# A small language-model tower on eight cores: the experts' up-projections in plain float32 on two 64-row halves of the array

## The chip, the cores and the metric

The kernel runs on the 8 cores of one Trainium2 chip. Each core takes two of the sixteen sequences and works alone; nothing is exchanged. The time is that of the slowest core, in microseconds (us) of the device. Its engines are TensorE (PE; its weight loads are listed apart as PEld), VectorE (DVE), ScalarE (ACT), GpSimd (POOL) and SyncE (SP). Each works through its own list of instructions strictly in the order written, and waits on semaphores.

## The reference, cut to what matters

The tower takes 16 sequences of 256 tokens and carries a residual stream `h` of 64 features:

```python
h = tokens(x)                                   # embedding, a 64-wide linear layer
h = h + retention(layernorm(h))                 # phases, cumulative memory, output
h = h + experts_gelu(layernorm(h))              # first mixture of experts
h = h + four_layers(layernorm(h))               # linear attention + feed-forward, x4
h = h + experts_relu(h_normed)                  # second mixture of experts

# a mixture: E = 8 experts, hidden width 256, the best 2 of 8 count for a token
scores = x @ Wg + bg                            # gate
w = softmax of the best two, 0 elsewhere
for e in range(8):
    y = act((x * g[e] + b[e]) @ W1[e] + b1[e])  # up: 64 -> 256 (g, b only in the first)
    out += w[:, e] * (y @ W2[e] + b2[e])        # down: 256 -> 64
```

Every expert is computed for every token, and the weight `w` is zero for six of the eight. All tensors are float32.

## The kernel before, in words

**Layout.** A core holds its 2 x 256 tokens in two ways. As rows, a tile `j` (0 or 1) has 128 tokens on the partitions and 2 x 64 columns: the 64 features of sequence 0, then those of sequence 1. Turned by TensorE, the features of the two sequences lie on partitions 0 to 63 and 64 to 127. `NS` = 2 is the number of sequences, `NJ` = 2 that of the tiles, `E` = 8 that of the experts and `HC` = 2 that of the 128-wide chunks of the hidden width. `m` is 0 for the first mixture and 1 for the second.

**The order of the whole** is: tables and embedding, retention, mixture 0, four layers, mixture 1. The order on each engine is written out by hand. Between the parts `keep_warm(n)` (L964) issues n matmuls of 128x512 bf16 whose result nobody reads.

**The operand of the experts.** `norm` (L677) writes the normalised tile `Xe`. `operand` on VectorE (L698) splits it: L702 rounds it into the upper part, L706 subtracts to get the lower part, both in `Xhl` in the rounded format fp32r. TensorE turns them (L1071), four fp32r matmuls with upper and lower part of one sequence side by side on the 128 rows of the array. ScalarE (L548, L551) and VectorE (L717) copy the result to `SA`, which so holds, on 128 partitions, 64 features of upper parts and 64 of lower parts for all 512 tokens.

**The weights.** For mixture 0 ScalarE multiplies W1 by the layer norm's gain and rounds it (`upper`, L471), VectorE makes the lower part (`lower`, L742, spread over five places). For mixture 1 VectorE does both (`split_weights`, L855), between its steps in mixture 0.

**Up.** `up(e)` (L1090) computes each 128-wide chunk of the hidden layer with two fp32r matmuls over 512 columns (L1097): weights' upper parts times operand, then weights' lower parts times operand, summed in one PSUM bank. One expert takes two banks, and the banks of expert e are those of expert e-2: `up(e)` waits until ScalarE has read them (`up_read`).

**Hidden.** `hidden(e)` on ScalarE (L512) applies Gelu or ReLU with the bias, 128x512 for each chunk (L518), and writes `Hd`, of which there are `HBUFS` = 3.

**Down.** `down(e)` (L1102) multiplies by W2 in plain float32: four matmuls of 256 columns (L1109) whose stationary part is 64 columns wide, sequence 0 to partitions 0 to 63 and sequence 1 to 64 to 127 of the result. A plain float32 matmul leaves two weight loads and two matmul records in the trace.

**The gate and its weights.** `gate` (L1078) multiplies `SA` by the gate's weights. `routes` on VectorE (L793) finds the best two, takes a tanh from ScalarE (L527), and writes the eight weights of each token, split in two parts (`chl`, L829 and L831). `turn_weights` (L1113) turns them, ScalarE copies them to `CT` (L530), and `spread(k)` (L1121) broadcasts the weights of experts 2k and 2k+1 over the 128 partitions. ScalarE copies each pair from PSUM to `Wb` in `weights_out(k)` (L521, L523). `weigh` (L834) adds the bias and multiplies by `Wb`, `gather` (L849) sums up.

**The two written orders that meet.** On TensorE, after the gate (L1133 to L1143): up 0, up 1, up 2, down 0, turn_weights; then for e from 3 to 7: up(e), spread(e-3) where e-3 is below 4, down(e-2); then down 6. The sum follows (`back`, L1148, down 7, L1152, L1158). On ScalarE (L525 to L537): hidden 0, tanh, hidden 1, copy of CT, hidden 2; then for e from 3 to 7: weights_out(e-3) where e-3 is below 4, hidden(e), and in mixture 0 for e = 3 and 4 `gain` (L502), which scales a weight of the layers.

Of the kernel before, what the change touches and what calls it, by code (L numbers as in the profile page):

```python
# [34 lines left out]
AHEAD = 2  # L35
HBUFS = 3
# [51 lines left out]
def lm_tower(nc, a, out):  # L88
    ctx = ExitStack()
    with ctx:  # L90
# [19 lines left out]
        Xhl = sb("Xhl", [P, NJ, NS, 2, D])  # L110
        XT = sb("XT", [P, W])
        SA = sb("SA", [P, NS, NJ, P])
# [25 lines left out]
        w1h = [sb(f"w1h{m}", [P, E, HID]) for m in range(2)]  # L138
        w1l = [sb(f"w1l{m}", [P, E, HID]) for m in range(2)]
# [8 lines left out]
        gws = sb("gws", [P, 2, 2, E])  # L148
# [58 lines left out]
        w1h_ready, gw_ready = sem("w1h_ready"), sem("gw_ready")  # L207
        w1_split = [sem(f"w1_split{m}") for m in range(2)]
# [12 lines left out]
        xe_ready, hi_ready, ratio_ready = sem("xe_ready"), sem("hi_ready"), sem("ratio_ready")  # L221
        op_ready = [sem(f"op_ready{j}") for j in range(NJ)]
# [56 lines left out]
        def operand_ps():  # L279
            return PS[:, 0, 0:NS * P]  # L280

        def late_operand_ps(s):

            return PS[:, 1 + s, 0:P]
# [24 lines left out]
        def up_bank(e, c):  # L309
            return PS[:, 2 * (e % 2) + c, :]  # L310
# [4 lines left out]
        gate_ps, ct_ps, wb_ps = PS[:, 4, 0:NG * 2 * E], PS[0:2 * KP, 4, 0:W], PS[:, 7, :]  # L315
# [127 lines left out]
        def _(act):  # L443
# [27 lines left out]
            def upper(experts):  # L471
                for e in experts:
                    ac.activation(w1h[0][:, e, :].bitcast(F32R), w1r[0][:, e, :], ACT.Copy,
                                  scale=lng[:, e:e + 1]).then_inc(w1h_ready, 1)
# [70 lines left out]
            def operand_out(m):  # L545

                act.wait_ge(sa_made[0], m + 1)
                ac.copy(SA[:, :, 0, :].bitcast(F32R),  # L548
                        operand_ps().rearrange("p (s t) -> p s t", s=NS)).then_inc(sa_read[0], 1)
                act.wait_ge(sa_made[1], NS * m + 1)  # L550
                ac.copy(SA[:, 0, 1, :].bitcast(F32R), late_operand_ps(0)).then_inc(sa_read[1], 1)  # L551

# [35 lines left out]
        def _(dve):  # L588
# [109 lines left out]
            def operand(m):  # L698

                def upper(j):  # L700
                    dve.wait_ge(xe_ready, NJ * m + j + 1)
                    ve.tensor_copy(Xhl[:, j, :, 0, :].bitcast(F32R), cols(tile(Xe, j))).then_inc(hi_ready, 1)  # L702

                def lower(j):
                    dve.wait_ge(hi_ready, NJ * m + j + 1)
                    ve.tensor_tensor(Xhl[:, j, :, 1, :].bitcast(F32R), cols(tile(Xe, j)), Xhl[:, j, :, 0, :],  # L706
                                     ALU.subtract).then_inc(op_ready[j], 1)

                again = None if m else 1
                norm(("moe", m), 0, Xe, xe_ready, again)  # L710
                upper(0)
                lower(0)
                norm(("moe", m), 1, Xe, xe_ready, again)
                upper(1)
                lower(1)
                dve.wait_ge(sa_made[1], NS * (m + 1))
                ve.tensor_copy(SA[:, 1, 1, :].bitcast(F32R), late_operand_ps(1)).then_inc(sa_read[1], 1)  # L717
# [24 lines left out]
            def lower(experts):  # L742

                for e in experts:
                    dve.wait_ge(w1h_ready, e + 1)
                    ve.scalar_tensor_tensor(w1l[0][:, e, :].bitcast(F32R), w1r[0][:, e, :], lng[:, e:e + 1],
                                            w1h[0][:, e, :], ALU.mult, ALU.subtract).then_inc(w1_split[0], 1)


# [3 lines left out]
            step(ve.tensor_copy(gws[:, :, 0, :].bitcast(F32R), gw))  # L753
            step.settle()
            ve.tensor_tensor(gws[:, :, 1, :].bitcast(F32R), gw, gws[:, :, 0, :], ALU.subtract).then_inc(gw_ready, 1)
            lower(range(0, 3))
            lower(range(3, 4))
# [14 lines left out]
            lower(range(4, 6))  # L772

# [19 lines left out]
            def routes(m):  # L793
# [3 lines left out]
                scores = t1  # L797
                step(ve.tensor_reduce(t1, gate_ps.rearrange("p (g w e) -> p g e w", g=NG, w=2), AX_X, ALU.add))
                step.settle()
                if m == 0:  # L800
                    dve.wait_ge(ratio_ready, 1)
                    scores = t2
                    step(ve.tensor_tensor(t2, t1, wide(ratio[:, 0, :], NG, E), ALU.mult))
                    step.settle()
# [50 lines left out]
            def split_weights(e):  # L855

                dve.wait_ge(w1_in[1], NS * 16)
                step(ve.tensor_copy(w1h[1][:, e, :].bitcast(F32R), w1r[1][:, e, :]))
                step.settle()
                ve.tensor_tensor(w1l[1][:, e, :].bitcast(F32R), w1r[1][:, e, :], w1h[1][:, e, :],  # L860
                                 ALU.subtract).then_inc(w1_split[1], 1)

            def experts(m):

                routes(m)
                if m == 0:
                    for e in range(AHEAD):
                        split_weights(e)
                for e in range(E):
                    if m == 0 and e + AHEAD < E:  # L870
                        split_weights(e + AHEAD)
# [3 lines left out]
                    if m == 0 and e < 2:  # L875
                        lower(range(E - 2 + e, E - 1 + e))
# [83 lines left out]
        def _(pe):  # L960
# [104 lines left out]
            def operand(m):  # L1065

                for j in range(NJ):
                    pe.wait_ge(op_ready[j], m + 1)
                    for s in range(NS):
                        dst = late_operand_ps(s) if j else operand_ps()[:, s * P:(s + 1) * P]  # L1070
                        ins = te.matmul(dst, Xhl[:, j, s, :, :].rearrange("p k d -> p (k d)").bitcast(F32R),  # L1071
                                        identr[:, :].bitcast(F32R), start=True, stop=True)
                        if j:
                            ins.then_inc(sa_made[1], 1)
                    if j == 0:
                        ins.then_inc(sa_made[0], 1)

            def gate(m):  # L1078
                pe.wait_ge(gw_ready, 1)
                for j in range(NJ):  # L1080
                    pe.wait_ge(sa_read[j], NS * (m + 1) if j else m + 1)
                    for s in range(NS):
                        c = (j * NS + s) * 2 * E
                        ins = te.matmul(gate_ps[:, c:c + 2 * E], SA[:, s, j, :].bitcast(F32R),
                                        gws[:, m, :, :].rearrange("p w e -> p (w e)").bitcast(F32R), start=True,
                                        stop=True)
                ins.then_inc(gate_made, 1)

            def experts(m):
                def up(e):  # L1090
                    i = m * E + e
                    for c in range(HC):
                        if e >= 2:
                            pe.wait_ge(up_read, HC * (i - 2) + c + 1)
                        pe.wait_ge(w1_split[m], e + 1)
                        for k, w in enumerate((w1h, w1l)):
                            ins = te.matmul(up_bank(e, c), w[m][:, e, c * P:(c + 1) * P].bitcast(F32R),  # L1097
                                            SA[:, :, :, :].rearrange("p s j t -> p (s j t)").bitcast(F32R),
                                            start=(k == 0), stop=(k == 1))
                        ins.then_inc(up_made, 1)  # L1100
# [244 lines left out]
```

## Time and profile before

| what | value |
|---|---|
| median of 3 runs | 144.04 us (143.54 to 144.45) |
| the profiled execution, its time | 144.0 us |
| its span on the slowest core (core 5), first to last instruction | 142.1 us |
| spans of the eight cores | 138.0 to 142.1 us |
| TensorE matmul busy | 126.3 us (89%), 727 records |
| VectorE busy | 84.2 us (59%) |
| ScalarE busy | 70.5 us (50%) |
| GpSimd busy | 33.9 us (24%) |
| TensorE's share of the chain that ended last | 63% |

How to read it: the profile is one execution. Its own time is 1.9 us more than the span of its slowest core, and is the median of the runs within 0.1 us. Positions are in us from the start of the span of core 5. Busy times of TensorE are modelled ends of pipelined matmuls and overlap each other; the distance between starts says more. "x8" behind a group is its number of records.

### The profile page before, as it was taken

How to read it: one execution, taken by the hardware profiler on the slowest of the kernel's cores; microseconds unless marked ns; L12 is line 12 of the kernel's file. 1: busy time of each engine (PE TensorE's matmuls, PEld its weight loads, DVE VectorE, ACT ScalarE, POOL GpSimd, SP SyncE). 2: the span in 40 equal slices, each digit the busy share in tenths (PEclk: the TensorE clock that was granted, in tenths of full speed). 3: DMA queues.
4: the chain of work that ended last, by engine and by line, in shares of the span. 5: the costliest groups of instructions: out<-in, count | busy, mean ns of one | idle time of the engine just before them, and what ended most of it. 6: DMA issues, size and time to landing. Idle time of an engine off the chain costs nothing.

```text
span 142.1 us, 2221 instructions; the slowest of 8 cores (138.0 to 142.1 us)
## 1 busy us (share of the span) xinstructions
PE 126.3 (89%) x727; PEld 85.5 (60%) x727; DVE 84.2 (59%) x342; ACT 70.5 (50%) x142; POOL 33.9 (24%) x61
## 2 busy tenths in 40 slices
PE   5379989999999999998899889978997999999990
PEld 2046446476655555685778577848774967555660
DVE  6052527976799857677466736773677277154360
ACT  3010098994269873183364245525461526675800
POOL 7911340033990000450330123021303030000000
PEclk9999999999999999999999999999999999999997
DMA  3999999982000000000000000000000000000001
GB/s 61 168 226 192 221 417 258 205 161 61 2 0 2 0 0 5 0 2 0 0 5 0 0 0 0 5 0 0 0 2 0 5 0 0 0 0 0 0 0 42
DMA packets 2251, 7.25 MB, mean 51 GB/s; under 512 B 544, under 2 KB 800, under 8 KB 1728
## 3 DMA queue, kind: packets, MB, share of 16 engines
q1 hardware_dynamic: 1904, 6.71, 20.3%
q10 hardware_dynamic: 336, 0.40, 1.4%
q8 instruction: 6, 0.10, 0.3%
q14 instruction: 5, 0.04, 0.1%
HBM read 6.97 MB, written 0.13 MB: 50 GB/s over the span
## 4 chain that ended last, share of the span: by engine, by line
PE 63%; DVE 18%; DMA 6%; ACT 6%; issue 3%; ACTq 0%
PE PS L1109 10%; PE PS L1097 10%; DMA pp_i<-in_itok 6%; PE PS L1254 5%; PE PS L967 4%; PE PS L997 4%; DVE mom L651 3%; PE PS L1261 3%; PE PS L989 3%; PE PS L1127 2%; PE PS L1227 2%; PE PS L1194 2%; DVE var L665 2%; DVE Cen L666 2%; ACT Ek L562 2%
## 5 line engine op out<-in xcount | busy, mean ns | idle before, releaser
L413 POOL TENSOR_TENSOR rt<-var,power 128x2 f32<-128x2 f32 x28 | 19.1, 694 | 75.5 <-DVE var L665 45.6
L518 ACT ACTIVATE Hd<-PS,moev 128x512 f32<-128x512 f32 x32 | 20.1, 688 | 2.4 <-PE PS L1097 2.4
L967 PE MATMUL PS<-warm 128*128 128x512 bf16 x63 | 19.7, 459 | 1.5 <-DVE warm L591 1.5
L1109 PE MATMUL PS<-Hd,w2m 128*64 128x256 f32 x128 | 16.9, 390 | 0.0
L651 DVE BATCH_NORM_STATS2 mom<-PS 128x6 f32<-128x128 f32 x22 | 6.5, 296 | 12.6 <-PE PS L1261 9.5
L1097 PE MATMUL PS<-SA,w1h 128*128 128x512 f32 x32 | 13.8, 431 | 0.0
L1097 PE MATMUL PS<-SA,w1l 128*128 128x512 f32 x32 | 12.7, 395 | 0.0
L967 PEld LDWEIGHTS PS<-warm 128*128 128x128 bf16 x63 | 6.6, 112 | 9.3 <-issue 4.5
L1109 PEld LDWEIGHTS PS<-Hd,w2m 128*64 128x64 f32 x128 | 7.9, 136 | 5.4 <-ACT Hd L518 1.5
L846 DVE SCALAR_TENSOR_TENSOR Tmp<-PS,moev,Wb 128x256 f32<-128x256 f32 x12 | 5.8, 483 | 8.2 <-PE PS L1109 8.2
L454 ACT COPY XT<-PS 128x128 f32<-128x128 f32 x9 | 2.4, 266 | 15.5 <-PE PS L997 15.4
L576 ACT ACTIVATE Hd<-PS,lvecs 128x256 f32<-128x256 f32 x16 | 7.0, 474 | 3.5 <-PE PS L1254 3.5
L1097 PEld LDWEIGHTS PS<-SA,w1h 128*128 128x128 f32 x32 | 6.0, 188 | 4.0 <-issue 3.1
L997 PE MATMUL PS<-ident,Xn 128*128 128x128 f32 x20 | 6.3, 333 | 2.2 <-DVE Xn L686 1.9
L1254 PE MATMUL PS<-XT,f_g 128*128 128x128 f32 x64 | 7.8, 275 | 0.0
L997 PEld LDWEIGHTS PS<-ident,Xn 128*128 128x128 f32 x20 | 2.9, 148 | 8.1 <-DVE Xn L686 6.8
L1261 PE MATMUL PS<-f,Hd 128*128 128x64 f32 x64 | 7.6, 272 | 0.0
L1254 PEld LDWEIGHTS PS<-XT,f_g 128*128 128x128 f32 x64 | 7.5, 192 | 0.0
L1261 PEld LDWEIGHTS PS<-f,Hd 128*128 128x128 f32 x64 | 7.5, 192 | 0.0
L686 DVE SCALAR_TENSOR_TENSOR Xn<-Cen,rt 128x128 f32<-128x128 f32 x20 | 5.9, 293 | 2.6 <-POOL rt L413 2.1
L1097 PEld LDWEIGHTS PS<-SA,w1l 128*128 128x128 f32 x32 | 6.0, 189 | 0.9
L523 ACT COPY Wb<-PS 128x512 f32<-128x512 f32 x8 | 4.7, 586 | 3.7 <-PE PS L1127 3.7
(222 smaller groups left out, 247.1 us busy)
## 6 DMA issues: line engine op xcount, KB each, us to landing
w1r<-in_w1e SPq DMA_DIRECT2D x4, 512.0 KB, 17.0
w2m<-in_w2e SPq DMA_DIRECT2D x2, 512.0 KB, 18.7
bd<-in_bd SPq DMA_DIRECT2D x1, 1024.0 KB, 14.9
f<-in_f SPq DMA_DIRECT2D x1, 1024.0 KB, 16.0
wa<-in_wa SPq DMA_DIRECT2D x1, 386.5 KB, 10.2
early<-in_early SPq DMA_DIRECT2D x1, 349.0 KB, 6.5
tok_i<-in_x ACTq DMA_DIRECT2D x1, 256.0 KB, 7.3
f<-in_f SPq DMA_DIRECT2D x1, 256.0 KB, 16.8
```

The lines of the kernel that those rows point to most:

```text
L413: gp.tensor_tensor(rt[:, slot, c], var[:, slot, c], power[:, c], ALU.pow).then_inc(done[j], 1)
L518: ac.activation(Hd[:, i % HBUFS, c, :], up_bank(e, c), ACT.Gelu if m == 0 else ACT.Relu, bias=b1a[:, m, e, c:c + 1]).then_inc(up_read, 1)
L576: ac.activation(Hd[:, j, c, 0:W], fup_ps(j, c), ACT.Gelu, bias=lvecs[:, l, 4 + c:5 + c]).then_inc(fup_read, 1)
L651: ve.bn_stats(mom[:, NS * j:NS * (j + 1), :].rearrange("p s k -> p (s k)"), srcs[j].rearrange("p (s d) -> p d s", s=NS)).then_inc(moments[ ...
L686: ve.scalar_tensor_tensor(cols(tile(dst, j)), cols(tile(Cen, j)), factor, wide(r, NS), ALU.mult, ALU.mult).then_inc(done, 1)
L846: ve.scalar_tensor_tensor(dst, down_slot(e), b2c[:, m, e:e + 1], Wb[:, e, :], ALU.add, ALU.mult).then_inc(down_read, 1)
L967: te.matmul(junk_ps, warm[:, 0:P], warm[:, :], start=True, stop=True)
L997: te.transpose(turned(j), tile(Xn, j), ident[:, :]).then_inc(xt_made[j], 1)
L1097: ins = te.matmul(up_bank(e, c), w[m][:, e, c * P:(c + 1) * P].bitcast(F32R), SA[:, :, :, :].rearrange("p s j t -> p (s j t)").bitcast(F32 ...
L1109: ins = te.matmul(down_slot(e)[s * D:(s + 1) * D, :], w2m[m][:, e, c * D:(c + 1) * D], Hd[:, i % HBUFS, c, s * S:(s + 1) * S], start=(c == ...
L1254: ins = te.matmul(fup_ps(j, c)[:, s * P:(s + 1) * P], f1_g[:, l, s, c * P:(c + 1) * P], tile(XT, j), start=True, stop=True)
L1261: ins = te.matmul(fdown_ps(j)[:, s * D:(s + 1) * D], Hd[:, j, c, s * P:(s + 1) * P], f2[:, l, c * D:(c + 1) * D], start=False, stop=(s == ...
```

## The change

The experts' up-projections no longer work on upper and lower parts. `SA` becomes the turned tile itself, with sequence 0 on partitions 0 to 63 and sequence 1 on 64 to 127. `up(e)` issues, for each chunk, two plain float32 matmuls: one for each sequence, 64 rows, 128 columns of weights, 256 tokens, with the result of sequence s in bank s of the expert's pair. The splitting on VectorE (`lower`, `split_weights`, `upper` and `lower` of `operand`) goes away, the first mixture's weights are scaled once by ScalarE, and the gate works on plain float32 with its weights twice on the diagonal (`gwd`). `hidden(e)` waits for the whole of `up(e)` and reads half of both banks for each chunk. `HBUFS` goes from 3 to 5. On ScalarE hidden 2 moves ahead of the copy of CT. On TensorE the order becomes: up 0, up 1, up 2, down 0, up 3, turn_weights, down 1, up 4; then for e from 2 to 6: spread(e-2) where e-2 is below 4, up(e+3) where that is below 8, down(e).

```diff
-AHEAD = 2
-HBUFS = 3
+HBUFS = 5
...
-        def up_bank(e, c):
-            return PS[:, 2 * (e % 2) + c, :]
+        def up_bank(e, s):
+            return PS[:, 2 * (e % 2) + s, :]
+
+        def up_half(e, c):
+
+            return PS[:, 2 * (e % 2):2 * (e % 2) + NS, c * S:(c + 1) * S]
...
             def experts(m):
                 def hidden(e):
+                    i = m * E + e
+                    act.wait_ge(up_made, i + 1)
+                    if i >= HBUFS:
+                        act.wait_ge(down_made, i - HBUFS + 1)
                     for c in range(HC):
-                        i = m * E + e
-                        act.wait_ge(up_made, HC * i + c + 1)
-                        if i >= HBUFS:
-                            act.wait_ge(down_made, i - HBUFS + 1)
-                        ac.activation(Hd[:, i % HBUFS, c, :], up_bank(e, c), ACT.Gelu if m == 0 else ACT.Relu,
+                        ac.activation(Hd[:, i % HBUFS, c, :].rearrange("p (s t) -> p s t", s=NS), up_half(e, c),
+                                      ACT.Gelu if m == 0 else ACT.Relu,
                                       bias=b1a[:, m, e, c:c + 1]).then_inc(up_read, 1)
...
                 hidden(1)
+                hidden(2)
                 act.wait_ge(ct_made, m + 1)
                 ac.copy(CT[:, :].bitcast(F32R), ct_ps).then_inc(ct_read, 1)
-                hidden(2)
                 for e in range(3, E):
                     if e - 3 < E // 2:
                         weights_out(e - 3)
...
             def operand(m):
 
-                def upper(j):
-                    dve.wait_ge(xe_ready, NJ * m + j + 1)
-                    ve.tensor_copy(Xhl[:, j, :, 0, :].bitcast(F32R), cols(tile(Xe, j))).then_inc(hi_ready, 1)
-
-                def lower(j):
-                    dve.wait_ge(hi_ready, NJ * m + j + 1)
-                    ve.tensor_tensor(Xhl[:, j, :, 1, :].bitcast(F32R), cols(tile(Xe, j)), Xhl[:, j, :, 0, :],
-                                     ALU.subtract).then_inc(op_ready[j], 1)
...
-                dve.wait_ge(sa_made[1], NS * (m + 1))
-                ve.tensor_copy(SA[:, 1, 1, :].bitcast(F32R), late_operand_ps(1)).then_inc(sa_read[1], 1)
+                dve.wait_ge(sa_made[1], m + 1)
+                ve.tensor_copy(tile(SA, 1), operand_ps(1)).then_inc(sa_read[1], 1)
...
             def operand(m):
 
                 for j in range(NJ):
-                    pe.wait_ge(op_ready[j], m + 1)
-                    for s in range(NS):
-                        dst = late_operand_ps(s) if j else operand_ps()[:, s * P:(s + 1) * P]
-                        ins = te.matmul(dst, Xhl[:, j, s, :, :].rearrange("p k d -> p (k d)").bitcast(F32R),
-                                        identr[:, :].bitcast(F32R), start=True, stop=True)
...
+                    pe.wait_ge(xe_ready, NJ * m + j + 1)
+                    te.transpose(operand_ps(j), tile(Xe, j), ident[:, :]).then_inc(sa_made[j], 1)
...
             def experts(m):
                 def up(e):
                     i = m * E + e
+                    if e >= 2:
+                        pe.wait_ge(up_read, HC * (i - 1))
+                    if m == 0:
+                        pe.wait_ge(w1g_ready, e + 1)
+                    else:
+                        pe.wait_ge(w1_in[1], NS * 16)
+                    w = w1r[1] if m else w1g
                     for c in range(HC):
-                        if e >= 2:
-                            pe.wait_ge(up_read, HC * (i - 2) + c + 1)
-                        pe.wait_ge(w1_split[m], e + 1)
-                        for k, w in enumerate((w1h, w1l)):
-                            ins = te.matmul(up_bank(e, c), w[m][:, e, c * P:(c + 1) * P].bitcast(F32R),
-                                            SA[:, :, :, :].rearrange("p s j t -> p (s j t)").bitcast(F32R),
-                                            start=(k == 0), stop=(k == 1))
-                        ins.then_inc(up_made, 1)
+                        for s in range(NS):
+                            hs = slice(s * D, (s + 1) * D)
+                            ins = te.matmul(up_bank(e, s)[:, c * S:(c + 1) * S], w[hs, e, c * P:(c + 1) * P], SA[hs, :],
+                                            start=True, stop=True)
+                    ins.then_inc(up_made, 1)
...
                 up(2)
                 down(0)
+                up(3)
                 turn_weights()
-                for e in range(3, E):
-                    up(e)
-                    if e - 3 < E // 2:
-                        spread(e - 3)
-                    down(e - 2)
-                down(E - 2)
+                down(1)
+                up(4)
+                for e in range(2, E - 1):
+                    if e - 2 < E // 2:
+                        spread(e - 2)
+                    if e + 3 < E:
+                        up(e + 3)
+                    down(e)
```

## Rows read from the trace of the kernel before

**Rows 1.** The page: busy time of the engines.

```profile
PE 126.3 (89%) x727; PEld 85.5 (60%) x727; DVE 84.2 (59%) x342; ACT 70.5 (50%) x142; POOL 33.9 (24%) x61
```

**Rows 2.** The chain that ended last, second mixture: start us, us, what.

```profile
118.23 2.90 PE PS L1097 x12
121.13 1.01 PE PS L1109 x8
...
125.94 0.43 PE PS L1127 x2
126.37 1.01 PE PS L1109 x8
127.38 1.13 PE PS L1097 x4
128.51 0.42 PE PS L1127 x2
...
133.64 1.88 PE PS L1109 x16
135.52 0.64 PE PS L1148 x4
...
138.46 0.02 issue
```

**Rows 3.** Timeline, one turn of the loop in the second mixture.

```profile
125.87 0.50 PE L1127 MATMUL PS<-CT,sel 32*128 32x256 f32 x2
...
126.30 1.08 PE L1109 MATMUL PS<-Hd,w2m 128*64 128x256 f32 x8
126.40 0.59 ACT L523 COPY Wb<-PS 128x512 f32<-128x512 f32 x1 [0.81 <-PE PS L1127]
126.89 1.27 ACT L518 ACTIVATE Hd<-PS,moev 128x512 f32<-128x512 f32 x2
127.31 0.19 PEld L1097 LDWEIGHTS PS<-SA,w1h 128*128 128x128 f32 x1 [0.39 <-issue]
```

**Rows 4.** Timeline, first matmul of the up-projections in either mixture.

```profile
37.89 0.48 PE L1097 MATMUL PS<-SA,w1h 128*128 128x512 f32 x1
...
118.09 0.48 PE L1097 MATMUL PS<-SA,w1h 128*128 128x512 f32 x1
```

**Rows 5.** The chain: idle-keeping matmuls (L967) early and late, float32 records on 64 rows (L1027).

```profile
15.43 4.38 PE PS L967 x10
...
30.56 1.82 PE PS L1027 x8
...
58.56 0.86 PE PS L967 x4
```

**Rows 6.** The chain ahead of the second mixture: its operand.

```profile
116.10 0.30 DVE Xe L686
...
117.02 0.45 PE PS L1071 x2
...
117.84 0.39 PE PS L1084 x2
```

**Rows 7.** Timeline of layer 0: a tile turned in plain float32.

```profile
60.41 0.29 DVE L686 SCALAR_TENSOR_TENSOR Xn<-Cen,rt 128x128 f32<-128x128 f32 x1 [0.36 <-POOL rt L413]
...
60.77 0.32 PE L997 MATMUL PS<-ident,Xn 128*128 128x128 f32 x1
...
61.20 0.29 DVE L693 COPY XT<-PS 128x128 f32<-128x128 f32 x1 [0.49 <-PE PS L997]
```

**Rows 8.** Core 4, stretches: busy us of PE, PEld, DVE, ACT, POOL; clock.

```profile
5.40:8.80 3.40, 1.70 (x11) 0.97 (x11) 2.94 (x8) 0.41 (x3) 2.90 (x3) 1.00 0.93 231
8.80:19.00 10.20, 9.31 (x26) 5.24 (x26) 3.52 (x19) 3.55 (x10) 3.38 (x6) 0.50 1.01 320
```

**Rows 9.** PE's waits: us in total, times, longest; core 4, then core 5.

```profile
PE PS L973 <- DVE ppR L627: 2.0, 1, 2.0
...
PE PS L997 <- DVE Xn L686: 1.9, 4, 0.5
```

More of the change, by code:

```diff
@@ L109, in lm_tower @@
         Xe = sb("Xe", [P, W])
[L110 removed]
         XT = sb("XT", [P, W])
[L112 removed]
+        SA = sb("SA", [P, W])
         mom = sb("mom", [P, NG, 3])
@@ L137, in lm_tower @@
         w1r = [sb(f"w1r{m}", [P, E, HID]) for m in range(2)]
-        w1h = [sb(f"w1h{m}", [P, E, HID]) for m in range(2)]
-        w1l = [sb(f"w1l{m}", [P, E, HID]) for m in range(2)]
+        w1g = sb("w1g", [P, E, HID])
         w2m = [sb(f"w2m{m}", [P, E, P]) for m in range(2)]
@@ L147, in lm_tower @@
         b1_rows = sb("b1_rows", [E, HID])
-        gws = sb("gws", [P, 2, 2, E])
+        gwd = sb("gwd", [P, 2, NS * E])
         Hd = sb("Hd", [P, HBUFS, HC, TOK])
@@ L206, in lm_tower @@
         ident_ready, sel_ready = sem("ident_ready"), sem("sel_ready")
-        w1h_ready, gw_ready = sem("w1h_ready"), sem("gw_ready")
-        w1_split = [sem(f"w1_split{m}") for m in range(2)]
+        w1g_ready, gw_zero, gw_ready = sem("w1g_ready"), sem("gw_zero"), sem("gw_ready")
         tab_lhs_ready, tab_made, tab_ready, hot_ready = (
@@ L220, in lm_tower @@
                                            for name in ("guarded", "guarded_again", "root", "root_again"))
-        xe_ready, hi_ready, ratio_ready = sem("xe_ready"), sem("hi_ready"), sem("ratio_ready")
-        op_ready = [sem(f"op_ready{j}") for j in range(NJ)]
+        xe_ready, ratio_ready = sem("xe_ready"), sem("ratio_ready")
         sa_made = [sem(f"sa_made{j}") for j in range(NJ)]
@@ L277, in turned, with operand_ps @@
             return PS[:, j, 0:P]
[L279 to L284, printed above, removed]
+        def operand_ps(j):
+            return PS[:, j, 0:P]
         junk_ps = PS[:, 7, :]
@@ L472, in upper @@
                 for e in experts:
-                    ac.activation(w1h[0][:, e, :].bitcast(F32R), w1r[0][:, e, :], ACT.Copy,
-                                  scale=lng[:, e:e + 1]).then_inc(w1h_ready, 1)
+                    ac.activation(w1g[:, e, :], w1r[0][:, e, :], ACT.Copy, scale=lng[:, e:e + 1]).then_inc(
+                        w1g_ready, 1)
             upper(range(0, 5))
@@ L547, in operand_out @@
                 act.wait_ge(sa_made[0], m + 1)
[L548 to L551, printed above, removed]
+                ac.copy(tile(SA, 0), operand_ps(0)).then_inc(sa_read[0], 1)
             keep(("moe", 0), o0_ps, [h1_ready] * NJ)
@@ L740, in _ @@
             turned_out(LN_EMB)
[L742 to L747, printed above, removed]
             dve.wait_ge(moev_in, 16)
@@ L752, in _ @@
             step(ve.tensor_copy(identr[:, :].bitcast(F32R), ident[:, :]))
-            step(ve.tensor_copy(gws[:, :, 0, :].bitcast(F32R), gw))
+            ve.memset(gwd[:, :, :], 0.0).then_inc(gw_zero, 1)
+            dve.wait_ge(gw_zero, 1)
+            for s in range(NS):
+                hs = slice(s * D, (s + 1) * D)
+                ve.tensor_copy(gwd[hs, :, s * E:(s + 1) * E], gw[hs, :, :]).then_inc(gw_ready, 1)
             step.settle()
-            ve.tensor_tensor(gws[:, :, 1, :].bitcast(F32R), gw, gws[:, :, 0, :], ALU.subtract).then_inc(gw_ready, 1)
-            lower(range(0, 3))
-            lower(range(3, 4))
             for s in range(NS):
@@ L771, in _ @@
             ve.tensor_tensor(cols(Vt[:, :]), cols(v0_ps), row(rows0[:, 0:D], NG), ALU.add).then_inc(v0_read, 1)
-            lower(range(4, 6))
             dve.wait_ge(consts_ready, 1)
@@ L853, in gather @@
                 ve.tensor_tensor(Acc[:, :], Acc[:, :], Tmp[:, e % 2, :], ALU.add).then_inc(acc_done, 1)
[L855 to L861, printed above, removed]
             def experts(m):
                 routes(m)
-                if m == 0:
-                    for e in range(AHEAD):
-                        split_weights(e)
                 for e in range(E):
-                    if m == 0 and e + AHEAD < E:
-                        split_weights(e + AHEAD)
                     weigh(m, e)
@@ L874, in experts @@
                         gather(m, e)
-                    if m == 0 and e < 2:
-                        lower(range(E - 2 + e, E - 1 + e))
             measure(("moe", 0), [o0_ps(j) for j in range(NJ)], None, o0_made, 1)
@@ L1067, in operand @@
                 for j in range(NJ):
-                    pe.wait_ge(op_ready[j], m + 1)
-                    for s in range(NS):
-                        dst = late_operand_ps(s) if j else operand_ps()[:, s * P:(s + 1) * P]
-                        ins = te.matmul(dst, Xhl[:, j, s, :, :].rearrange("p k d -> p (k d)").bitcast(F32R),
-                                        identr[:, :].bitcast(F32R), start=True, stop=True)
[L1073 to L1076, printed above, removed]
+                    pe.wait_ge(xe_ready, NJ * m + j + 1)
+                    te.transpose(operand_ps(j), tile(Xe, j), ident[:, :]).then_inc(sa_made[j], 1)
             def gate(m):
-                pe.wait_ge(gw_ready, 1)
+                pe.wait_ge(gw_ready, NS)
                 for j in range(NJ):
[L1081 to L1086, printed above, removed]
+                    pe.wait_ge(sa_read[j], m + 1)
+                    ins = te.matmul(gate_ps[:, j * NS * E:(j + 1) * NS * E], tile(SA, j), gwd[:, m, :], start=True,
+                                    stop=True)
                 ins.then_inc(gate_made, 1)
@@ L1091, in up @@
                     i = m * E + e
-                    for c in range(HC):
-                        if e >= 2:
-                            pe.wait_ge(up_read, HC * (i - 2) + c + 1)
-                        pe.wait_ge(w1_split[m], e + 1)
-                        for k, w in enumerate((w1h, w1l)):
-                            ins = te.matmul(up_bank(e, c), w[m][:, e, c * P:(c + 1) * P].bitcast(F32R),
-                                            SA[:, :, :, :].rearrange("p s j t -> p (s j t)").bitcast(F32R),
-                                            start=(k == 0), stop=(k == 1))
-                        ins.then_inc(up_made, 1)
+                    if e >= 2:
[5 more added lines that the diff above has]
+                    w = w1r[1] if m else w1g
+                    for c in range(HC):
+                        for s in range(NS):
+                            hs = slice(s * D, (s + 1) * D)
+                            ins = te.matmul(up_bank(e, s)[:, c * S:(c + 1) * S], w[hs, e, c * P:(c + 1) * P], SA[hs, :],
+                                            start=True, stop=True)
+                    ins.then_inc(up_made, 1)
                 def down(e):
```

12 lines of the change are left out of this document (3 added, 9 removed).

## The prediction

> **What bounds the kernel now.** I read the page first: TensorE has 89% busy time, ScalarE 50%, VectorE 59% [rows 1]. Then the chain that ended last, in the second mixture. The reader is to see that it is TensorE without a break from the first up-projection to the end: 12 records of L1097 in 2.90 us, then turns of one up-projection (1.13), one spread (0.43) and one down-projection (1.01), 2.57 us a turn, from 125.94 to 128.51 [rows 2]. Then the timeline of such a turn [rows 3], for what ScalarE does beside it: it waits 0.81 us for the spread, copies Wb from 126.40, does the hidden pair from 126.89 to 128.16, and waits again. Nothing on TensorE waits for it, because up(e) needs only hidden(e-2), finished a turn earlier. The two mixtures last 58.56 - 37.89 = 20.7 us and 138.46 - 118.09 = 20.4 us from their first up-projection to their last matmul [rows 2, 4, 5]. So a gain must come from TensorE's work, and a loss can come from a wait that the new order puts into its list.
>
> **The price of an up-projection.** Inside a run of one kind it costs 2.90 / 3 = 0.97 us now, and 1.13 with the change of array shape at its edges [rows 2]. New: four float32 matmuls of 256 columns, eight records. The nearest rows are the down-projections: also eight float32 records of 256 columns, in pairs on two halves of the array, there halves of columns. Two of them take 1.88 us and one takes 1.01 [rows 2], so one without an edge takes 0.87 and an edge costs 0.14. The upper bound is float32 records on 64 rows all on the same half: eight in 1.82 us [rows 5]. I take 0.87 without an edge, as the row halves go to different banks as the column halves go to different partitions; with edges 1.05, since the first load has 128 columns instead of 64 and is exposed (between 1.01 and 1.13, where edges cost 0.14 and 0.16). The lower bound is 0.87 in all places. By itself this saves 0.08 to 0.1 us on each of 16, 1.5 us in all. The count of edges doesn't change: 19 changes of array shape in a mixture by either order.
>
> The Trainium skill, page "TensorE: Matmul & The Clock Gate", Part 3 (Measured speedup vs the span model), reports 3.07x for four row tiles, not 4x. By that (0.77 of the full gain) the up-projection would take 1.13 instead of 0.87. The rows show no such loss for column halves: eight records in 0.87, half of the 1.82 of one half alone. I keep the rows, and weigh the loss under rival B.
>
> **The operand.** Now the last tile goes Xe (116.10), two steps of splitting, turning (117.02), copy, gate (117.84): 1.74 us [rows 6]. In layer 0 a tile in plain float32 takes 0.36 from Xn to the turning and 0.43 to the copy, which takes 0.29 [rows 7]; with 0.05 to the gate, 1.13. This saves 0.6 in mixture 1. In mixture 0 the tile stands behind the warming matmuls, and I take 0.5. Bounds: nothing, where something else is as late, and 0.8. Sum: 1.1 us off the path.
>
> **What is hidden anyway.** The splitting of weights on VectorE (0.7 us an expert in mixture 0) runs beside TensorE's bound loop, and ScalarE scales the weights of mixture 0 as before. Taking these away: 0. The reduction that the gate loses (0.26) is off the path too, since turn_weights now stands behind up 3. The two gains of ScalarE (0.73 each) fall in its waits. ScalarE's pair may cost a little more with two banks in one read; I take 0 and at most 0.05 a pair.
>
> **The order, which decides.** On ScalarE weights_out(e-3) still stands ahead of hidden(e). On TensorE spread(e-2) now stands directly ahead of up(e+3), which must have hidden(e+1) behind it, since the banks of e+3 are those of e+1. But hidden(e+1) stands behind weights_out(e-2), and that waits for this very spread(e-2). So for up 5, 6 and 7 (spreads 0, 1, 2) TensorE issues the spread and then waits for ScalarE to do the copy and the whole pair, although the input of the pair has been ready for a long time. Behind the waiting up(e+3) stand down(e) and the next spread, and for these wait VectorE and ScalarE. The five Hd buffers change nothing in it: the banks are still two pairs. One turn becomes a ring, priced by [rows 3]:
> - spread's start to Wb copy: 126.40 - 125.87 = 0.53
> - Wb copy to hidden: 126.89 - 126.40 = 0.49
> - hidden pair: 1.27
> - to the waiting TensorE: 0.05
> - up 1.05, down 1.01
> Sum 4.40 us instead of 2.57. TensorE is idle about 2.0 of these.
>
> **One mixture, walked through** (0 is the first up-projection's start). Hidden 0 now waits for all eight records: 1.2, and ends at 2.45. Up 2 needs its banks and starts at 2.5, not at 1.9. Then up 2 0.97 (3.5), down 0 1.01 (4.5), up 3 1.05 (5.55), turn_weights 0.24 (5.8), down 1 1.01 (6.8), up 4 1.05 (7.85). Three ring turns of 4.40: spread 3 at 21.05. Down 6 needs hidden 6, which is behind the copy for spread 3: 0.53 + 0.49 + 1.27 + 0.05 = 2.34, so 23.4. Then down 6 1.01, L1148 0.64 [rows 2], down 7 1.01, and twice 0.64 for L1152 and L1158: 27.35. That is 6.95 more than the 20.4 of mixture 1 and 6.65 more than the 20.7 of mixture 0.
>
> **Sum.** 144.0 of the profiled execution + 6.95 + 6.65 - 1.1 = 156.5 us. The up-projections' own saving is inside the walk. The median of the runs is 144.04, so the same number holds for it.
>
> **Rivals.**
> A. The clock falls. TensorE is granted 2.4 GHz through both mixtures: warming matmuls of 512 columns come at 0.86 / 4 = 0.215 us there, and at 0.438 in the first 20 us [rows 5], where they run at 1.2 GHz. On core 4 the granted clock is full from 5.4 to 8.8 us and then half for 10.2 us [rows 8], after TensorE had waited 2.0 us in one piece [rows 9] and then done short work. In the layers the longest such wait is 0.5 us [rows 9], and the clock held. The ring's waits of 2.0 us lie in between, but half of each turn is dense work, unlike there. If it falls, up, down and spread (some 2.0 us of streaming in a turn) take twice as long: 2.0 us a turn, for one or two turns or for a whole phase and its tail. That is 4 to 16 us on top: 160 to 172, typically 163.
> B. The halves overlap not at all or only partly. Against it is [rows 2], for it that no row has two row halves at work. Some seven up-projections of a mixture are on the path (up 0, 2, 3, 4 and the ring's three), so 14 x (1.82 - 0.87) = 13.3: 169.8. Half of that loss gives 163.2; anything between 156.5 and 169.8 is possible. By the Trainium skill's figure above (same page and section) it would be 14 x 0.26 = 3.6 us, an estimate: 160.1.
> C. TensorE stays the bound. For it: ScalarE is half idle, and there are five Hd buffers. It decides if hidden(e+1) gets done ahead of the spread's copy; then no ring exists, only the later up 2 (0.6 a mixture) stands against the savings: 144.0 - 1.1 - 1.5 + 1.2 = 142.6, and down to 141.4 without that wait. Against it: the order of both lists is as written, and an engine doesn't overtake.
> D. The change does less than it says: the saving at the operand doesn't come, 157.6. This is inside the forecast's range.
>
> **Chances.** Forecast with D 0.68, its own range 154.5 to 158.5 (up-projection 0.97 to 1.13 with edges gives -1 to +1, operand 0 to 1.3, pair +0.5). A 0.13. B 0.14, a third of it above 166. C 0.05. The range from 151 to 166 holds the forecast and the milder part of A and B, and leaves out C, the worst of A and of B, 0.15 or so in all. Faster by over 1% (about what a measurement of this kernel can tell from no change) needs C at its better end: 0.03. Within 1%: 0.02. Slower: 0.95.
>
> **What would show it right or wrong.** In the profile after: (1) a chain in both mixtures that alternates between spread, Wb copy, hidden pair, up, down, with turns of 4.4 us; wrong if the turns are near 2.6. (2) TensorE's longest waits on ScalarE's hidden, three of 2.0 us and one of about 1 us in each mixture; (3) ScalarE's wait for the spread 2.7 us instead of 0.8. (4) Eight records of an up-projection within 0.9 us in pairs of starts; rival B if within 1.8. (5) A granted clock of 1.0 from 20 to 150 us; rival A if a stretch at half follows the first of the waits. (6) The gate 0.6 us sooner after Xe in mixture 1. The layers between must take what they took, some 56 us. The forecast is wrong as a whole if hidden(e+1) starts ahead of spread(e-2).

## The result and the profile after

The changed kernel takes 166.13 us (median of 10 runs, 164.06 to 166.98), against 143.62 us (10 runs, 142.88 to 146.34) of the kernel before measured beside it: a ratio of 1.149 with an interval of 1.143 to 1.156. It is slower by 22 us. Some executions of every kernel here, the kernel before included, have a lower granted clock on some cores and run longer; the ratios leave them out. The forecast was 156.5 us in a range of 151 to 166. The median lies 0.1 us above that range; as a ratio to the kernel before, 1.149 is just within it (166 / 144.04 = 1.152), and the forecast itself was 1.087. The direction is the forecast's, and so is the greater part of the loss. 8 to 9 us of the 22 are those of rival A, the clock, which had been given a chance of 0.13.

The profiled execution took 165.27 us with a span of 163.6 us, on core 7. The page of after, busy times:

```profile
PE 137.7 (84%) x787; PEld 89.8 (55%) x787; DVE 74.3 (45%) x309; ACT 70.0 (43%) x140; POOL 33.8 (21%) x61
...
PEclk9999999999987655999999999999999999555589
```

VectorE has 10 us less to do, as the splits are gone, and the kernel is slower all the same. TensorE has 11 us more busy time, though the same matmuls at full clock take 125.4 us (e2 below), less than the 126.3 before. The second line (granted clock, in tenths, in 40 slices of the span) says why: it falls in two places, and these are the two mixtures. The same by stretches of core 7 (columns: stretch, its length, busy us of PE, PEld, DVE, ACT, POOL, granted clock, DMA share, GB/s):

```profile
47.60:51.00 3.40, 3.40 (x18) 1.56 (x14) 0.00 (x0) 0.08 (x1) 0.00 (x0) 0.50 0.00 0
51.00:54.40 3.40, 1.56 (x12) 0.97 (x13) 0.91 (x2) 2.36 (x4) 0.00 (x0) 1.00 0.02 5
54.40:64.60 10.20, 8.36 (x36) 4.20 (x32) 1.82 (x4) 3.08 (x6) 0.00 (x0) 0.50 0.00 0
64.60:139.80 75.20, 67.02 (x463) 50.52 (x461) 42.90 (x183) 34.10 (x71) 14.29 (x21) 1.00 0.00 1
139.80:156.80 17.00, 13.31 (x54) 6.65 (x50) 2.73 (x6) 5.13 (x9) 0.00 (x0) 0.50 0.00 1
```

Half of the 2.4 GHz, that is 1.2 GHz, for 13.6 us in the first mixture and for 17 us in the second; full in the layers between. All eight cores have such stretches in both mixtures, at different places.

The chain that ended last on core 7, second mixture (start, us, what), which answers to [rows 2]:

```profile
130.68 1.13 PE PS L1046 x8
...
136.21 0.44 PE PS L1075 x2
...
137.15 1.28 ACT Hd L513 x2
138.48 1.13 PE PS L1046 x8
139.61 1.72 PE PS L1057 x8
141.33 0.74 PE PS L1075 x2
...
142.57 1.28 ACT Hd L513 x2
143.89 2.08 PE PS L1046 x8
145.97 1.90 PE PS L1057 x8
147.88 0.74 PE PS L1075 x2
```

(L1046 is now up, L1057 down, L1075 spread, L513 hidden, L519 the copy to Wb.) Where [rows 2] had TensorE alone, the chain now alternates: spread, copy, hidden pair, up, down, spread. The turn from 141.33 to 147.88 takes 6.55 us. The turn before it shows the clock's fall in its middle: up 1.13, as at full clock, and the down behind it 1.72 instead of 1.01. A turn wholly at full clock stands in the trace of core 5, first mixture:

```profile
46.46 0.44 PE PS L1075 x2
...
46.92 0.59 ACT Wb L519
47.51 1.18 ACT Hd L513 x2
...
48.73 1.14 PE PS L1046 x8
49.87 1.01 PE PS L1057 x8
50.88 0.44 PE PS L1075 x2
```

50.88 - 46.46 = 4.42 us, where the forecast had 4.40. TensorE's wait in it, from the list of waits of core 7 (us in total, times, longest), and one of these waits by itself:

```profile
PE PS L1046 <- ACT Hd L513: 12.1, 8, 1.8
```
```profile
47.12 1.64 PE L1046 MATMUL PS<-SA,w1g 64*128 64x256 f32 x8 [1.84 <-ACT Hd L513]
```

Six of the eight are the ring's, of 1.84 us; two are the wait of up 2 for its banks, 0.5 us.

**The span, added up.** The first up-projection and what follows on the last matmul, in either mixture of core 7 (timeline, then chain):

```profile
36.76 0.49 PE L1046 MATMUL PS<-SA,w1g 64*128 64x256 f32 x2
...
128.18 0.49 PE L1046 MATMUL PS<-SA,w1r 64*128 64x256 f32 x2
```
```profile
69.09 0.86 PE PS L921 x4
...
161.03 0.29 DVE H L910
```

The mixtures last 69.09 - 36.76 = 32.3 us and 161.03 - 128.18 = 32.85 us, against 20.7 and 20.4 before [rows 2, 4, 5] and 27.35 in the walk. That is +11.65 and +12.45. From the end of one mixture to the first up-projection of the next it is 59.1 us, before 59.5. The ends of the span are 2.2 us shorter (another core is the slowest). Sum +21.5, which is 163.6 - 142.1.

### The profile page after: what moved, and what is told of

Read it like the earlier page. It is cut to its first block, busy times and chain, and to the rows that moved or that the text cites. A ratio compares the mean times of both kernels' runs of the same rounds, so it can differ in the third digit from the quotient of the medians.

```text
span 163.6 us, 2280 instructions; the slowest of 8 cores (157.3 to 163.6 us)
## 1 busy us (share of the span) xinstructions
PE 137.7 (84%) x787; PEld 89.8 (55%) x787; DVE 74.3 (45%) x309; ACT 70.0 (43%) x140; POOL 33.8 (21%) x61
## 4 chain that ended last, share of the span: by engine, by line
PE 60%; ACT 15%; DVE 9%; DMA 8%; issue 4%; SPq 2%; ACTq 0%
PE PS L1057 13%; PE PS L1046 12%; DMA w1r<-in_w1e 8%; ACT Hd L513 7%; PE PS L1205 4%; PE PS L1075 3%; PE PS L921 3%; PE PS L951 3%; PE PS L1212 3%; DVE mom L644 2%; ACT w1g L468 2%; PE PS L1178 2%; PE PS L1145 2%; ACT Ek L555 1%; DVE var L658 1%
## 5 line engine op out<-in xcount | busy, mean ns | idle before, releaser
L1057 PE MATMUL PS<-Hd,w2m 128*64 128x256 f32 x128 | 23.9, 510 | 0.1
L513 ACT ACTIVATE Hd<-PS,moev 128x512 f32<-128x512 f32 x32 | 20.0, 691 | 3.8 <-PE PS L1046 3.8
L921 PE MATMUL PS<-warm 128*128 128x512 bf16 x63 | 19.7, 459 | 1.5 <-DVE warm L584 1.5
L519 ACT COPY Wb<-PS 128x512 f32<-128x512 f32 x8 | 4.7, 586 | 29.0 <-PE PS L1075 29.0
L1046 PE MATMUL PS<-SA,w1r 64*128 64x256 f32 x64 | 10.7, 466 | 6.0 <-ACT Hd L513 6.0
L1057 PEld LDWEIGHTS PS<-Hd,w2m 128*64 128x64 f32 x128 | 9.9, 172 | 10.3 <-issue 7.0
L1046 PE MATMUL PS<-SA,w1g 64*128 64x256 f32 x64 | 10.3, 451 | 6.1 <-ACT Hd L513 6.1
L644 DVE BATCH_NORM_STATS2 mom<-PS 128x6 f32<-128x128 f32 x22 | 6.5, 296 | 12.6 <-PE PS L1212 9.5
L921 PEld LDWEIGHTS PS<-warm 128*128 128x128 bf16 x63 | 6.6, 112 | 9.3 <-issue 4.5
L1046 PEld LDWEIGHTS PS<-SA,w1r 64*128 64x128 f32 x64 | 6.6, 219 | 8.7 <-ACT Hd L513 7.6
L1046 PEld LDWEIGHTS PS<-SA,w1g 64*128 64x128 f32 x64 | 6.2, 207 | 8.6 <-ACT Hd L513 7.6
```

What stands on the lines that cost most here:

```text
L513: ac.activation(Hd[:, i % HBUFS, c, :].rearrange("p (s t) -> p s t", s=NS), up_half(e, c), ACT.Gelu if m == 0 else ACT.Relu, bias=b1a[:, m ...
L644: ve.bn_stats(mom[:, NS * j:NS * (j + 1), :].rearrange("p s k -> p (s k)"), srcs[j].rearrange("p (s d) -> p d s", s=NS)).then_inc(moments[ ...
L921: te.matmul(junk_ps, warm[:, 0:P], warm[:, :], start=True, stop=True)
L1046: ins = te.matmul(up_bank(e, s)[:, c * S:(c + 1) * S], w[hs, e, c * P:(c + 1) * P], SA[hs, :], start=True, stop=True)
L1057: ins = te.matmul(down_slot(e)[s * D:(s + 1) * D, :], w2m[m][:, e, c * D:(c + 1) * D], Hd[:, i % HBUFS, c, s * S:(s + 1) * S], start=(c == ...
```

## The experiments

Theory O: the two hand-written orders make a ring (spread, copy, hidden, up), and the ring's waits make the clock fall. Theory R: the row halves themselves cost it. Each ratio is to the kernel before, run beside it on the same chip, with its 95% interval behind it.

**e1, the changed kernel with hidden one step ahead on ScalarE.** All else stays, TensorE's list too.

```diff
                 hidden(2)
+                hidden(3)
                 act.wait_ge(ct_made, m + 1)
                 ac.copy(CT[:, :].bitcast(F32R), ct_ps).then_inc(ct_read, 1)
-                for e in range(3, E):
-                    if e - 3 < E // 2:
-                        weights_out(e - 3)
-                    hidden(e)
+                for e in range(4, E + 1):
+                    if e - 4 < E // 2:
+                        weights_out(e - 4)
+                    if e < E:
+                        hidden(e)
```

(The gains of the layers' weights stay behind the same experts' weights_out, one expert further on.)

> The changed kernel with one thing moved: on ScalarE hidden(3) stands ahead of the copy of CT, and then weights_out(k) is followed by hidden(k+4) instead of hidden(k+3); TensorE's list and the row halves are as in the change. Theory O (the order of the two lists makes the ring, and the ring's waits make the clock fall): the ring is gone, no up-projection waits 2 us for ScalarE, the clock stays at 2.4 GHz through both mixtures, and the time is that of rival C of the prediction, 142 to 144 us, 0.99 of the kernel before. Theory R (the row halves themselves cost it, through their shape or the clock): nothing is gained by the move, 160 us or more, clock still at half in parts of both mixtures.

Measured: 143.02 us, ratio 0.998 (0.994 to 1.003). Hidden moved by one step in ScalarE's list takes away some 22 us (a ratio of 1.149 becomes 0.998). The chain on core 1, second mixture:

```profile
129.60 0.42 PE PS L1077 x2
130.02 1.06 PE PS L1048 x8
131.08 1.01 PE PS L1059 x8
132.10 0.43 PE PS L1077 x2
```

Turns of 2.50 us (132.10 - 129.60), no ScalarE in them after the first one: spread (L1077), up (L1048), down (L1059). Of its up-projections only up 2 still waits for ScalarE, 0.6 us at most, and the granted clock is full in both mixtures. Theory R is out. Rival C, the price of a world without the ring, was put at 142.6 us, 0.990 of the kernel before; the measured ratio is a little above it.

**e2, the change in the old order of both lists.** What is left is the row halves, the operand, the missing splits and `HBUFS = 5`.

```diff
                 down(0)
-                up(3)
                 turn_weights()
-                down(1)
-                up(4)
-                for e in range(2, E - 1):
-                    if e - 2 < E // 2:
-                        spread(e - 2)
-                    if e + 3 < E:
-                        up(e + 3)
-                    down(e)
+                for e in range(3, E):
+                    up(e)
+                    if e - 3 < E // 2:
+                        spread(e - 3)
+                    down(e - 2)
+                down(E - 2)
```

> The changed kernel with both lists, TensorE's and ScalarE's, in the order of the kernel before: what the plain float32 halves, the shorter operand and the missing splits are worth alone. Theory O: 141.5 to 143.5 us, 0.98 to 0.995 of before; an up-projection with edges takes 1.05 to 1.07 us against 1.13, up 2 waits 0.6 us for its banks. Theory R: slower than before, over 150 us.

Measured: 142.66 us, ratio 0.994 (0.991 to 0.997). The arithmetic of the change is worth 0.9 us (0.4 to 1.4) when the lists keep their order. An up-projection with edges takes 1.06 (core 1):

```profile
48.06 1.01 PE PS L1057 x8
49.08 1.06 PE PS L1046 x8
```

The mixtures themselves are no shorter for it: 59.96 - 39.13 = 20.83 us and 139.82 - 119.04 = 20.78 us on this core, against 20.7 and 20.4 before. Hidden 0 now starts only when the whole of up 0 is done, so up 2 waits for its banks, 0.56 and 0.50 us, and this takes back what the cheaper up-projections save. What the trace shows of a gain is at the operand (further down, 0.77 us), and it doesn't account for all of the 0.9:

```profile
41.69 1.13 PE L1046 MATMUL PS<-SA,w1g 64*128 64x256 f32 x8 [0.56 <-ACT Hd L513]
```

**e3, the kernel before in the new order.** The split arithmetic of the kernel before, with the two lists of the change and `HBUFS = 5`; the diff of e2 the other way round, on the old functions.

> The kernel before (rounded upper and lower parts over the whole array) with the new order of both lists and five Hd buffers: the order alone. Theory O: the ring is there too, a little shorter since up(e+3) can begin when half of hidden(e+1) is done (turns of 3.9 us at full clock, waits of 1.4 us): 153 us if the clock holds, up to 160 if it falls, as in the change. Theory R: as before, 143 to 146 us.

Measured: 158.12 us, ratio 1.103 (1.092 to 1.114) (four executions: 156.7, 157.4, 158.8 and 169.1 us). So the ring costs the old arithmetic as well. Its waits are shorter here, since up can start when half of the hidden pair is read. Core 3 (line of the waits, then a stretch of the second mixture):

```profile
PE PS L1097 <- ACT Hd L518: 7.6, 6, 1.3
```
```profile
137.60:147.80 10.20, 8.94 (x33) 4.43 (x32) 1.82 (x4) 3.30 (x6) 0.00 (x0) 0.50 0.01 2
```

Six waits of 1.27 us, and the clock falls in the mixtures on six of the eight cores, on some of them in one mixture only: mean granted clock of the cores 0.92 to 1.0, in the change 0.88 to 0.96.

**e4, the ring left, its waits filled.**

```diff
                     if e + 3 < E:
+                        keep_warm(8, PS[:, 4, :])
                         up(e + 3)
```

> The changed kernel, ring left as it is, with eight warming matmuls (128x512 bf16, into PSUM bank 4, which nothing else uses then) between spread(e-2) and up(e+3), three times in each mixture: 1.72 us of TensorE work inside a wait of 2.0 us. Theory O with the clock as its second half: the granted clock stays at 1.0 through both mixtures and the time falls to what the prediction had for the ring at full clock, 155 to 158 us, 8 to 10 us less than the change, by adding work. If the clock has no part in it (the added time is the ring's own, or a contention): 165 us or more, as the change.

Measured: 156.86 us, ratio 1.093 (1.085 to 1.101). Work was added, 48 matmuls, and the kernel became 9.3 us faster than the change (8 us by the ratios, 1.149 and 1.093). The clock on core 1 over both mixtures, and one turn:

```profile
47.00:63.00 16.00, 15.14 (x98) 7.68 (x98) 5.25 (x13) 8.32 (x15) 0.00 (x0) 1.00 0.00 1
...
134.00:153.00 19.00, 16.78 (x108) 8.84 (x106) 5.93 (x15) 7.02 (x13) 0.00 (x0) 1.00 0.00 1
```
```profile
136.53 0.42 PE PS L1075 x2
136.96 1.83 PE PS L921 x8
...
138.80 1.14 PE PS L1046 x8
139.94 1.01 PE PS L1057 x8
140.95 0.42 PE PS L1075 x2
```

The turn is 4.42 us, the same ring, now with warming matmuls (L921) where the wait was. The time is the forecast's within 0.4 us, and as a ratio 1.093 against the forecast's 1.087. This splits the loss of the change: 13 us for the ring at full clock, 8 to 9 us for the clock.

**e7, the waits filled in part**: as e4 with `keep_warm(3, ...)`.

> e4 with three warming matmuls in each of the ring's waits instead of eight: 0.65 us of work, so that some 1.3 us of each wait stay empty, where it was 2.0 in the change and 0.3 in e4. If a wait of this length is short enough for the clock: as e4, 156 to 158 us, clock 1.0. If not: between e4 and the change, 158 to 165 us, with stretches at half clock in the mixtures on some cores.

Measured: 156.96 us, ratio 1.091 (1.084 to 1.098), as e4. The longest wait ahead of an up-projection is 1.09 us (core 7), and no core has a stretch at half clock in the mixtures (four have one in the first 25 us, ahead of them, as core 4 of the kernel before has in [rows 8]):

```profile
PE PS L1046 <- ACT Hd L513: 7.6, 8, 1.1
```
```profile
47.00:63.00 16.00, 11.89 (x79) 6.07 (x80) 4.94 (x11) 8.89 (x16) 0.00 (x0) 1.00 0.01 1
```

**e5, half after half.** e2 with the loops of up turned round, so that the list no longer alternates between the halves.

```diff
-                    for c in range(HC):
-                        for s in range(NS):
+                    for s in range(NS):
+                        for c in range(HC):
```

> e2 (row halves, old order of the lists) with the four matmuls of an up-projection issued half after half: sequence 0's two chunks, then sequence 1's two, instead of alternating. Same matmuls, same banks, same waits. If the halves work side by side only when they alternate in the list: four records of one half one after another at about 0.216 us, an up-projection of 1.7 to 1.9 us with edges instead of 1.06, and 16 x 0.7 = 11 us more than e2 less what the waits for ScalarE absorb, 150 to 154 us. If the engine reorders between halves by itself: as e2, 142 to 143 us, starts in pairs.

Measured: 142.98 us, ratio 0.992 (0.989 to 0.996), as e2. The chain on core 6 shows eight records in 1.07 us:

```profile
122.91 1.07 PE PS L1046 x8
123.98 0.43 PE PS L1075 x2
```

With one half after the other it would be the 1.82 of [rows 5]. So here the two halves work side by side in either order of the list. That rival B is out is shown by this and by the 1.06 of e2.

**e6, a third pair of banks for up 2.** e2 with the wait for the banks removed.

```diff
+        def up_base(e):
+            return 6 if e == 2 else 2 * (e % 2)
...
-            return PS[:, 2 * (e % 2) + s, :]
+            return PS[:, up_base(e) + s, :]
...
+                hidden(2)
                 act.wait_ge(ct_made, m + 1)
                 ac.copy(CT[:, :].bitcast(F32R), ct_ps).then_inc(ct_read, 1)
-                hidden(2)
...
-                    if e >= 2:
+                    if e >= 3:
                         pe.wait_ge(up_read, HC * (i - 1))
+                    if i == 2:
+                        pe.wait_ge(b1_ready, 1)
...
+                    if k == 0:
+                        pe.wait_ge(up_read, HC * (m * E + 3))
```

(`up_half` and spread follow suit.)

> e2 with up(2) writing to a third pair of banks (6 and 7, not in use at that point), so that it doesn't wait for hidden(0), and with hidden(2) ahead of the copy of CT on ScalarE. Removes the wait of 0.6 us ahead of up(2) in either mixture. Theory: TensorE runs up 0, 1, 2 in one go as in the kernel before; part of the 0.6 us comes back as a wait for the gate's weights at turn_weights: 0.3 to 0.6 us gained in each mixture, 141.5 to 142.2 us, 0.985 to 0.99 of before. Rival: the wait only moves to turn_weights and up(3), time as e2 (0.994).

Measured: seven executions between 152.6 and 153.7 us and one of 142.32; no comparison with the kernel before can be made of that. In the seven, two to six cores have spans of 149 to 152 us and the others 137 to 142.

**e8, the same again.**

> e6 once more, unchanged. In e6 seven of eight executions had a granted clock of 0.81 on the cores of a die or more from about 41 us to the end (spans 150 us), and undisturbed cores had 137 to 140 us. If three up-projections of row halves in one go, right behind the warming matmuls, bring this about: most executions again near 152 us. If it was an accident of that chip or hour: 141.5 to 142.5 us.

Measured: 152.1 to 153.0 us in all four executions. Two cores of one execution, core 0 and then core 2, by stretches:

```profile
36.00:41.00 5.00, 4.37 (x38) 3.10 (x39) 3.57 (x25) 3.65 (x8) 4.96 (x5) 0.99 0.01 2
41.00:58.00 17.00, 17.00 (x108) 9.68 (x108) 5.94 (x13) 9.81 (x18) 0.00 (x0) 0.81 0.00 1
58.00:115.00 57.00, 53.59 (x318) 43.55 (x316) 34.17 (x140) 24.22 (x49) 12.31 (x19) 0.81 0.00 1
```
```profile
41.00:58.00 17.00, 16.95 (x118) 10.41 (x120) 8.40 (x25) 10.58 (x20) 2.24 (x4) 1.00 0.00 1
```

On core 0 the granted clock is 0.81 from about 41 us, some 2 us after the three up-projections, to the end of the kernel, through the layers too, and the span is 150.3 us; core 2 keeps its clock and has 137.1 us.

**e9, with four warming matmuls ahead of either mixture instead of nine.**

> e6 with four warming matmuls instead of nine ahead of either mixture, so that TensorE has some 1.1 us less dense work directly before the three up-projections. If the dense stretch as a whole brings the granted clock to 0.81: fewer such executions than in e8 and a time of 141.5 to 142.5 us in most. If not: as e8. If the pause makes the clock fall to half instead: stretches at 0.5 in the mixtures.

Measured: 142.03 us once and 150.9 to 152.2 us three times. One in four doesn't differ from one in twelve by enough to say that the warming matmuls have a part in it. The third outcome that had been named came too, in part: in the execution of 142.03 us, three of the eight cores have the clock at half at the start of the first mixture, core 7 for this stretch:

```profile
36.00:38.80 2.80, 2.80 (x16) 2.22 (x16) 1.95 (x18) 1.03 (x2) 2.80 (x4) 0.50 0.00 0
```

What e6 to e9 show: 14 of 16 executions with three up-projections of row halves in one go have the clock of 0.81 on some cores, 2 of the 22 of the kernel before beside them, none of the 8 of e5 on the same chip and none of the 10 of e2 on another. The kernel before has it now and then too, so it isn't peculiar to these kernels; what sets it off is not settled, and what e6 would gain without it stays open.

Not tried: a signal to ScalarE after each chunk of an up-projection, as the kernel before had it. Both chunks of a sequence share a bank, so ScalarE would read a bank that TensorE still writes.

## Why the prediction was right, and where it was not

**What bounds, and the ring.** Right, and shown: e1 takes the ring away by a move in one list, e3 puts it into the kernel before. The turn was 4.40 in the sum and 4.42 in the trace; its wait was "about 2.0" and is 1.84.

**The walk.** 27.35 us for a mixture at full clock. On core 1 of e4, whose clock holds, the two take 65.00 - 37.37 = 27.63 us and 151.66 - 124.08 = 27.58 us, and e4 has 156.86 us where the sum had 156.5.

**The price of an up-projection.** 1.05 was taken, 1.06 is measured inside the loop, 1.13 behind a wait. The column halves of the down-projections were the right row to go by. By the Trainium skill's figure for four row tiles (page "TensorE: Matmul & The Clock Gate", Part 3, Measured speedup vs the span model), carried over to two tiles, one would take 0.87 / 0.77 = 1.13 us and with the 0.18 of the edges some 1.3 us, an estimate. The traces of e2 and e5 don't agree with that: 1.06 and 1.07.

**The operand.** Over-sized: 1.1 us was taken for the two mixtures together, and it is 0.77. The prediction's own piece is right in mixture 1, from the last Xe to the gate: 1.09 us below, 1.74 in [rows 6]. Core 7 of the change:

```profile
125.20 0.30 DVE L644 BATCH_NORM_STATS2 mom<-PS 128x6 f32<-128x128 f32 x1 [0.20 <-PE PS L1212]
...
126.57 0.29 DVE L679 SCALAR_TENSOR_TENSOR Xe<-Cen,rt 128x128 f32<-128x128 f32 x1 [0.46 <-POOL rt L408]
...
127.66 0.59 PE L1029 MATMUL PS<-gwd,SA 128*128 128x16 f32 x4 [0.34 <-ACT SA L544]
```

The kernel before, core 5:

```profile
114.67 0.30 DVE L651 BATCH_NORM_STATS2 mom<-PS 128x6 f32<-128x128 f32 x1 [0.20 <-PE PS L1261]
```

What the sum had left out is that the gate got dearer: all four of its records now stand behind the copies and take 0.52 us to the first up-projection (127.66 to 128.18), where two of the four stood there and took 0.25 (117.84 to 118.09). From the last statistics on VectorE (L644, before L651) to the first up-projection, the whole is 128.18 - 125.20 = 2.98 us, 118.09 - 114.67 = 3.42 before, so 0.44 is saved; in the first mixture 3.16 against 3.49, so 0.33.

**What is hidden anyway.** Right in that VectorE's 10 us less moved nothing: e2 has them too and is 0.9 us faster. But of the 1.5 us that the up-projections were to save by themselves nothing reached the time in e2, as up 2 waits 0.5 us in either mixture. The prediction had this wait in its walk and in rival C.

**The step that failed** is the choice between the forecast and rival A, by which the clock entered the sum at nothing: "The ring's waits of 2.0 us lie in between, but half of each turn is dense work, unlike there." The trace of before had a wait of 0.5 us with the clock kept (core 5, layers) and one of 2.0 with the clock lost on core 4, and the dense half was taken to tip it. It did not. Rival A's own price was right in size: 2.0 us a turn, 4 to 16 us in all, measured 6.55 - 4.42 = 2.1 a turn and 8 to 9 in all. Its time of 163 is 3 us under the 166.13 measured. The predicted 156.5 is the ring without the clock; with it the sum is some 165. The forecast's own range, 154.5 to 158.5 us with a chance of 0.68, missed. That the ratio ends just inside the wide range is luck, not a merit of the forecast: the milder part of A and B had been taken into the range, and what came is at its very edge.

**The marks set.** For rival A it was "a stretch at half follows the first of the waits". On core 7 it follows the first (47.6), on core 5 the second (54.7). "TensorE's longest waits on ScalarE's hidden, three of 2.0 us": three of 1.84. The "one of about 1 us" is that of down 6 for hidden 6: 0.8 once on core 5, and in both mixtures of e7. "ScalarE's wait for the spread 2.7": it is 2.15 at the first and more at half clock. "The gate 0.6 us sooner after Xe in mixture 1": 0.65. The layers: 56.1 us before and after, as forecast.

## What to carry to other kernels

Where each engine has a hand-written list, look for a ring: A's step k stands ahead of B's step in one list, and B's step needs what A's list puts behind. Neither deeper buffers nor faster arithmetic open it; moving one step by one place does (e1: 22 us). When a change makes TensorE wait for 1 to 2 us in every turn, price the lost clock beside the wait itself, and if the wait can't go, cheap matmuls in it pay (e7: three for each wait, 8 to 9 us back of the 22). Test a reordering apart from the arithmetic that it comes with: here the one costs some 22 us, 13 by its waits and 8 to 9 by the clock, and the other gains 0.9.

## What the runs showed that had not been expected

- With the ring's waits of 1.84 us and 2.5 us of work between them, the granted clock fell to half on all eight cores of the profiled execution; with 1.27 us (e3), on six of eight; with 1.09 us and 0.65 us of warming matmuls ahead (e7), on none. On core 7 of the change it stayed at half for 3.4, 10.2 and 17 us, while up-projections took up to 2.08 us and down-projections up to 1.97.
- The two row halves of the array run side by side whether their matmuls alternate in the list (e2, 1.06 us for eight records) or stand half after half (e5, 1.07 us).
- The granted clock can be 0.81 on some cores from one point of the kernel to its end, through the layers too, and the spans of these cores are 149 to 152 us instead of 137 to 142 (e6, e8, e9).
